# Staging the columns of the first eight shells inside the matrix's unused quarter, with one ring for the rest

### What does this kernel compute?

```python
# x: (8, 2048, 128), adj: (2048, 2048), W: (128, 128), all float32
h = jnp.maximum(layernorm(x), 0.0)
A_norm = relu((adj + adj.T) * 0.5)
D = sum(A_norm, axis=1)
d = where(D > 0, D ** -0.5, 0.0)
L_norm = eye(N) - d[:, None] * A_norm * d[None, :]
out = x + relu(einsum('nm,bmo->bno', L_norm, einsum('bnf,fo->bno', h, W)))
```

### What was edited?

The two rings become one of the same size, 87 blocks, which holds all rows and the columns of shells 8 to 15. The columns of shells 0 to 7 go, in float32, into 16 slots of four blocks in rows 8 to 15, columns 1024 to 2047 of `mat`, where the kernel writes nothing of the matrix before shell 8. Shells 0 to 7 instead of 0 to 3 come in pieces; a column piece waits only for the transposes of the piece 16 before it. The written-out orders of TensorE, VectorE, ScalarE and GpSimd are replaced by others that hold the same steps.

```diff
-    ROWS, COLS, XLN, DIAG = 55, 32, 4, 3
-    PIECED, BANKS, ACT_HI = 4, 4, 16
+    RING, XLN, DIAG, BANKS = 87, 4, 3, 4
+    EARLY, ACT_HI = NB // 2, 16
...
+    place, after, at = {}, {}, 0
+    for k in range(NB):
+        for kind, n in (("row", NB - k), ("col", NB - 1 - k if k >= EARLY else 0)):
+            if n == 0:
+                continue
+            if at + n > RING:
                 at = 0
...
+            over = [u for u, (o, size) in place.items() if o < at + n and at < o + size]
+            after[kind, k] = [max((j for kd, j in over if kd == which), default=-1) for which in ("row", "col")]
+            place[kind, k] = (at, n)
             at += n
...
         def col_part(k, j, n=1):
 
-            o = (ROWS + col_at[k] + j - k - 1) * P
-            return stage[:, o:o + n * P]
+            if k >= EARLY:
+                o = (place["col", k][0] + j - k - 1) * P
+                return stage[:, o:o + n * P]
+            slot = (t_before[k] + (j - k) // BPC) % NB
+            o = N // 4 + (j - k) % BPC * P
+            return mat_floats[:, EARLY + slot // 2, slot % 2, o:o + n * P]
...
+            def place_free(kind, k):
+
+                row, col = after[kind, k]
+                if row >= 0:
+                    sp.wait_ge(lo_done, row + 1)
+                    sp.wait_ge(diag_done, row + 1)
+                if col >= 0:
+                    sp.wait_ge(adjT_ready, t_before[col + 1])
...
             def load_pieces(k):
+                place_free("row", k)
                 for i, (j, n) in enumerate(blocks_of(k)):
-                    if i == 0:
-                        row_free(k)
-                        col_free(k)
                     load_row(k, j, n, piece_here[k][i])
+                    c = t_before[k] + i - NB
+                    if c >= 0:
+                        pe_done = max(q for q in range(NB) if t_before[q] <= c)
+                        sp.wait_ge(adjT_ready, t_before[pe_done + 1])
                     if j == k:
                         load_col(k, k + 1, n - 1, piece_here[k][i])
                     else:
                         load_col(k, j, n, piece_here[k][i])
-                    if i == 1:
+                    if i == 1 and k < XLN:
                         load_xln(k)
 
-            for k in range(PIECED):
+            for k in range(EARLY):
                 load_pieces(k)
-            for k in range(PIECED, NB):
+            for k in range(EARLY, NB):
                 load_shell(k)
...
-            "T0.0 W12 T0.1 W12 T0.2 W12 T0.3 W10 T1.0 W14 T1.1 W28 T1.2 M0.0 M0.1 M0.2 T1.3 T2.0 C0 "
-            "M0.3 T2.1 P0.0 P0.1 T2.2 T2.3 P0.2 T3.0 P0.3 T3.1 C1 M1.0 M1.1 M1.2 P1.0 T3.2 M1.3 T3.3 "
...
+            "T0.0 W12 T0.1 W12 T0.2 W12 T0.3 W10 T1.0 W14 T1.1 W28 T1.2 M0.0 T1.3 M0.1 M0.2 T2.0 C0 "
+            "M0.3 P0.0 T2.1 T2.2 T2.3 P0.1 P0.2 T3.0 P0.3 T3.1 C1 M1.0 M1.1 T3.2 M1.2 P1.0 M1.3 T3.3 "
```

More of the change, by code:

```diff
@@ L47, in gnn_kernel @@
     assert F == P and B % 2 == 0 and NB % BPC == 0
[L50 to L54, removed]
+    place, after, at = {}, {}, 0
[4 more added lines that the diff above has]
+            if at + n > RING:
                 at = 0
-            first.append(at)
-            over = [j for j in range(k) if first[j] < at + n and at < first[j] + blocks[j]]
-            last.append(max(over, default=-1))
+            over = [u for u, (o, size) in place.items() if o < at + n and at < o + size]
+            after[kind, k] = [max((j for kd, j in over if kd == which), default=-1) for which in ("row", "col")]
+            place[kind, k] = (at, n)
             at += n
[L60 to L64, removed]
     def blocks_of(first):
@@ L89, in gnn_kernel @@
         mat = sb("mat", [P, NB, 2, N], F16)
-        stage = sb("stage", [P, STAGE], F32)
+        stage = sb("stage", [P, RING * P], F32)
         xln = sb("xln", [P, XLN, 2, F], F32)
@@ L138, in gnn_kernel @@
         w_here = sem("w_here")
-        shell_here = [sem(f"shell_here{k}") for k in range(PIECED, NB)]
+        shell_here = [sem(f"shell_here{k}") for k in range(EARLY, NB)]
         xln_here = [sem(f"xln_here{s}") for s in range(XLN)]
-        piece_here = [[sem(f"piece_here{k}_{i}") for i in range(NCH)] for k in range(PIECED)]
+        piece_here = [[sem(f"piece_here{k}_{i}") for i in range(len(blocks_of(k)))] for k in range(EARLY)]
         adjT_ready = sem("adjT_ready")
@@ L195, in gnn_kernel @@
         mat_words = mat.bitcast(U32)
+        mat_floats = mat.bitcast(F32)
         tp_words = tp.bitcast(U32)
@@ L202, in row_part @@
         def row_part(k, j, n):
-            o = (row_at[k] + j - k) * P
+            o = (place["row", k][0] + j - k) * P
             return stage[:, o:o + n * P]
         def col_part(k, j, n=1):
-            o = (ROWS + col_at[k] + j - k - 1) * P
-            return stage[:, o:o + n * P]
+            if k >= EARLY:
[4 more added lines that the diff above has]
+            return mat_floats[:, EARLY + slot // 2, slot % 2, o:o + n * P]
         def transfers(k):
@@ L276, in load_shell @@
             def load_shell(k):
-                row_free(k)
-                load_row(k, k, NB - k, shell_here[k - PIECED])
+                place_free("row", k)
+                load_row(k, k, NB - k, shell_here[k - EARLY])
                 if k + 1 < NB:
-                    col_free(k)
-                    load_col(k, k + 1, NB - 1 - k, shell_here[k - PIECED])
-                if k < XLN:
-                    load_xln(k)
+                    place_free("col", k)
+                    load_col(k, k + 1, NB - 1 - k, shell_here[k - EARLY])
             def load_pieces(k):
+                place_free("row", k)
                 for i, (j, n) in enumerate(blocks_of(k)):
-                    if i == 0:
-                        row_free(k)
-                        col_free(k)
                     load_row(k, j, n, piece_here[k][i])
+                    c = t_before[k] + i - NB
+                    if c >= 0:
+                        pe_done = max(q for q in range(NB) if t_before[q] <= c)
+                        sp.wait_ge(adjT_ready, t_before[pe_done + 1])
                     if j == k:
@@ L386, in _ @@
             variances(3)
-            variances(4)
             roots(3)
             g_neg2(3)
+            variances(4)
+            roots(4)
             variances(5)
-            roots(4)
-            g_neg2(4)
             roots(5)
             variances(6)
+            g_neg2(4)
+            roots(6)
             g_neg2(5)
             variances(7)
-            roots(6)
+            g_neg2(6)
             roots(7)
             variances(8)
-            g_neg2(6)
             roots(8)
+            g_neg2(7)
             variances(9)
-            g_neg2(7)
+            variances(10)
             roots(9)
             g_neg2(8)
-            variances(10)
             g_neg2(9)
@@ L409, in _ @@
             variances(11)
+            g_neg2(10)
             roots(11)
-            g_neg2(10)
             variances(12)
@@ L477, in sums @@
                 r = row_part(k, j, n)
-                if k < PIECED:
+                if k < EARLY:
                     dve.wait_ge(piece_here[k][i], 32)
                 elif i == 0:
-                    dve.wait_ge(shell_here[k - PIECED], 16 * transfers(k))
+                    dve.wait_ge(shell_here[k - EARLY], 16 * transfers(k))
                 dve.wait_ge(adjT_ready, t_before[k] + i + 1)
@@ L573, in _ @@
             sums(0, 0)
+            statistics2(0)
+            aggregate2(0)
             sums(0, 1)
@@ L576, in _ @@
             sums(0, 3)
-            statistics2(0)
-            aggregate2(0)
             sums(1, 0)
@@ L585, in _ @@
             lo_half(0, HALF, NB)
+            diagonal(0)
             sums(1, 1)
             sums(1, 2)
-            diagonal(0)
+            sums(1, 3)
             statistics2(1)
-            sums(1, 3)
             aggregate2(1)
+            sums(2, 0)
+            diagonal_lo(0)
+            add_colsums(0)
             g_lo2(0)
[L593 to L596, removed]
             degree(1)
             positive(1)
+            diagonal(1)
+            statistics2(2)
             sums(2, 1)
+            gains2(1)
             aggregate2(2)
-            diagonal(1)
-            gains2(1)
             shifts2(1)
@@ L606, in _ @@
             lo_half(1, 2, NB)
+            g_lo2(1)
             sums(3, 0)
-            g_lo2(1)
             sums(3, 1)
+            diagonal_lo(1)
             add_colsums(1)
-            diagonal_lo(1)
+            lo_half(2, 3, NB)
             degree(2)
+            sums(3, 2)
+            sums(3, 3)
+            positive(2)
             statistics2(3)
-            positive(2)
-            lo_half(2, 3, NB)
             gains2(2)
             shifts2(2)
-            sums(3, 2)
+            add_colsums(2)
@@ L619, in _ @@
             aggregate2(3)
[L620 to L625, removed]
             degree(3)
             positive(3)
-            aggregate2(4)
             sums(4, 0)
```

(265 more changed lines are left out.)

### What does the profiler show before the change?

One profiled execution on the slowest core, in us unless ns is written; L12 is line 12 of the kernel. 1 busy time (PEld: TensorE's weight loads), 2 busy tenths in 40 slices (PEclk: granted clock), 3 DMA queues, 4 the chain that ended last, 5 costly groups with the idle time before them and its releaser, 6 DMA issues.

```text
span 417.9 us, 7111 instructions
## 1 busy us (share of the span) xinstructions
PE 401.1 (96%) x2672; PEld 218.6 (52%) x2672; DVE 168.4 (40%) x586; ACT 138.3 (33%) x324; POOL 109.8 (26%) x122
## 2 busy tenths in 40 slices
PE   5987899999999999999999999999999999999996
PEld 4854786555444444444444444444444444444475
DVE  1897799863006500480047103640066004800002
ACT  1799599965210411041103111131104110411121
POOL 0142144453204510342004410451045102420120
PEclk9999899999999999999999999999999999999999
DMA  7997991007510113001400140012101140010001
GB/s 233 330 314 253 323 292 43 25 15 218 160 30 2 48 48 104 2 25 52 125 2 25 50 125 0 25 50 79 46 0 50 40 112 2 25 52 25 25 27 51
DMA packets 57897, 36.07 MB, mean 86 GB/s; under 512 B 1936, under 2 KB 55056, under 8 KB 57872
## 3 DMA queue, kind: packets, MB, share of 16 engines
q1 hardware_dynamic: 54608, 34.15, 27.8%
q10 hardware_dynamic: 3264, 1.57, 1.4%
HBM read 27.33 MB, written 8.39 MB: 85 GB/s over the span
## 4 chain that ended last, share of the span: by engine, by line
PE 58%; DVE 20%; POOL 7%; SPq 4%; DMA 4%; ACT 3%; issue 3%; POOLq 0%; ACTq 0%; DVEq 0%
PE acc L1137 16%; PE acc L1139 16%; PE acc L1138 16%; DVE stage L815 7%; DVE stats L803 5%; POOL rstd L442 4%; DMA stage<-in_adj_dram 4%; PE acc L1237 3%; SPq L265 2%; POOL inv L368 2%; DVE mv L808 2%; PE tp L1144 2%; DVE stage L795 2%; PE tp L1145 1%; PE tp L1146 1%
## 5 line engine op out<-in xcount | busy, mean ns | idle before, releaser
L1137 PE MATMUL acc<-mat,g 128*128 128x512 f16 x496 | 188.0, 379 | 0.3 <-ACT mat L881 0.3
L1139 PE MATMUL acc<-mat,g 128*128 128x512 f16 x496 | 188.0, 379 | 0.0
L1138 PE MATMUL acc<-mat,g 128*128 128x512 f16 x496 | 188.0, 379 | 0.0
L795 DVE SCALAR_TENSOR_TENSOR stage<-stage,acc 128x512 f16<-128x512 f16 x31 | 21.2, 685 | 190.6 <-ACT stage L1041 190.6
L1139 PEld LDWEIGHTS acc<-mat,g 128*128 128x128 f16 x496 | 48.5, 98 | 58.5
L1137 PEld LDWEIGHTS acc<-mat,g 128*128 128x128 f16 x496 | 48.5, 98 | 52.0 <-ACT mat L881 0.5
L1138 PEld LDWEIGHTS acc<-mat,g 128*128 128x128 f16 x496 | 48.5, 98 | 51.1
L434 POOL TENSOR_TENSOR stage<-stage 128x512 f32<-128x512 f32 x31 | 45.0, 1452 | 85.7 <-ACT stage L1050 85.7
L1050 ACT ACTIVATE stage<-tp,y_out 128x128 f32<-128x128 f32 x124 | 35.4, 369 | 88.3 <-PE tp L1146 85.5
L1041 ACT ACTIVATE stage<-acc 128x512 f16<-128x512 f32 x31 | 18.6, 601 | 86.9 <-PE acc L1139 85.7
L815 DVE TENSOR_SCALAR stage<-stage,mv,gain 128x128 f32<-128x128 f32 x96 | 30.7, 393 | 22.6 <-POOL gain L444 22.6
(11 more groups left out here) (67 smaller groups left out, 345.3 us busy)
## 6 DMA issues: line engine op xcount, KB each, us to landing
stage<-in_x_dram SPq DMA_DIRECT2D x16, 512.0 KB, 5.0
out_dram<-stage SPq DMA_DIRECT2D x31, 256.0 KB, 2.3
stage<-in_adj_dram SPq DMA_DIRECT2D x24, 256.0 KB, 5.6
stage<-in_adj_dram SPq DMA_DIRECT2D x8, 192.0 KB, 5.6
xln<-in_x_dram ACTq DMA_DIRECT2D x12, 128.0 KB, 3.8
stage<-in_adj_dram SPq DMA_DIRECT2D x2, 704.0 KB, 6.0
stage<-in_adj_dram SPq DMA_DIRECT2D x2, 640.0 KB, 9.5
stage<-in_adj_dram SPq DMA_DIRECT2D x2, 576.0 KB, 12.2
```

What stands on the lines that cost most here:

```text
L795: nc.vector.scalar_tensor_tensor(out=u16[:, j % 2, 1], in0=u16[:, j % 2, 0], scalar=U_DOWN, in1=acc[:, j, :], op0=ALU.mult, op1=ALU.subtra ...
L1137: nc.tensor.matmul(acc[:, j, :], g[:, par, m, 0, :], mat[:, m, 0, cols], start=(m == 0), stop=False)
L1138: nc.tensor.matmul(acc[:, j, :], g[:, par, m, 1, :], mat[:, m, 0, cols], start=False, stop=False)
L1139: return nc.tensor.matmul(acc[:, j, :], g[:, par, m, 2, :], mat[:, m, 1, cols], start=False, stop=(m == NB - 1))
```

### What were the times without the change?

| | |
|---|---|
| median of three runs | 418.43 us (418.4 to 421.09) |
| the profiled execution's own time | 419.74 us |
| its span | 417.9 us |
| TensorE busy | 401.1 us (96%) |
| VectorE busy | 168.4 us (40%) |
| ScalarE busy | 138.3 us (33%) |
| GpSimd busy | 109.8 us (26%) |
| read from memory, written | 27.33 MB, 8.39 MB |

### Faster or slower?

Change in run time: -1.1%.

The changed kernel takes 414.59 us (413.93 to 415.58) against 418.9 us for the kernel before on the same chips, a ratio of 0.9894 with a 95% interval of 0.9859 to 0.9928. Measured a second time in a larger set it took 414.22 us against 418.41 us, a ratio of 0.9898 (0.9881 to 0.9915). So the gain is about 4.2 us.

The account below looks back on a forecast made before the run. TensorE bounds the steady loop; TensorE, VectorE and ScalarE together pace the transfer-fed build. Counting 4.1 us for 40 to 50 us with its clock, plus half a microsecond, gave 4.6 us less: 413.8 us, between 410.8 and 417.2 us.

Parts of the forecast that it names:

- the room: Staging in the build: with 87 blocks, rows of shells 0 to 5 fit without wait, ending the 231 GB/s transfer dip.
- 0.5 us of the rest: Build, 20 to 50 us: half a microsecond counted from TensorE's idle time outside the 40 to 50 us stretch.
- the first term: Build, 40 to 50 us: TensorE's idle time of 2.86 us, counted as saved.
- the second: Build, 40 to 50 us: clock lost by TensorE at 0.83 of full speed, 1.2 us, counted as saved.
- the third: Build, 20 to 50 us: half a microsecond of TensorE's other idle time, counted as saved.
- the 4.6 us counted: Whole kernel: total predicted saving, 4.1 us from the 40 to 50 us stretch with its clock plus half a microsecond.
- The clock term: Build, 40 to 50 us: granted clock of 0.83 costs TensorE 7.14 x 0.17 = 1.2 us, counted as saved.
- The strongest way to the other side: Build: VectorE and ScalarE bound it, TensorE waits for them instead of data, smaller transfers cost SyncE more; 419.5 us.

### Why was the prediction nearly right in size and partly wrong in its steps?

**The main cause of the gain is that adjacency data comes in time for the transposes, and under the old orders the room in the staging alone brings the greater part of it.** With the new places alone, orders and whole shells as before, the kernel took 415.53 us against 418.45, 2.9 of the some 4.2 us of the whole change. The wait of 5.6 us for a diagonal on SyncE, the dip of the transfers to 231 GB/s and TensorE's stall of 3.07 us at 40 us were gone with it. The forecast was 413.8 us, from 2.9 us of TensorE's idle time, 1.2 us of lost clock and 0.5 us of the rest. The new places alone gave as much as the first term; the second is hardly in the medians, and the third cannot be told apart in the runs. That the gain of 4.2 us lies near the 4.6 us counted is in part luck, as the next paragraphs show. The ratio of 0.9894 (0.9859 to 0.9928) doesn't settle whether the kernel is faster by over 1%, the case that was given a chance of 0.55.

**The shell was the wrong one.** The prediction said that the row of shell 3, the first that does not fit in 55 blocks, waits for the diagonal of shell 0. So the code has it, but that diagonal was done in time: SyncE's timeline shows shell 3 issued almost without a wait. The long wait was shell 5's, for the diagonal of shell 2, which ended at 33.25 us; shell 5 was issued at 33.32. The size of the wait was read rightly, since it came from the view of waits and not from the count of blocks.

**Room and pieces stand in for each other under the old orders.** The prediction gave all to the room. Pieces alone, in the old rings, took 416.95 us, 1.5 us less than before, since TensorE no longer waited for all 21 blocks of shell 5. Room alone gave 2.9 us, and room with pieces 415.83 us, no more than room alone. So the stall had two causes in series, a late issue and a semaphore for the whole shell, and the removal of either ends it. The room has some 1.4 us more; that this is because the transfers also end earlier fits the traces (259 GB/s between 50 and 60 us against 337 with pieces alone, where TensorE waits another 0.96 us for data), and no run tested it by itself.

**The clock term was sized from an execution that is not the median one.** The prediction took 1.2 us from a granted clock of 0.83 between 40 and 50 us; in finer stretches the loss is 1.7 us. But that stands in the profiled execution, 419.74 us at a mean granted clock of 0.994. Of 30 further executions of the kernel before, the nine with a mean clock of 0.994 or less have a median of 419.35 us, and the other 21, at 0.997 or more, one of 418.24 us. The size of the term is right for an execution that pays it, 1.1 us between these medians, but the median run did not pay it, so its removal is hardly in the 4.2 us; it can account for much of what the two profiles differ by beyond that (5.8 us). No trace of the executions at the higher clock was kept, so that TensorE stalled in them as in the profiled one is not shown. In the kernel with whole shells and new orders most executions pay it: nine at a mean clock of 0.996 or less took 417.44 to 418.19 us, three at 1.0 took 415.77 to 416.62 us.

The Trainium skill tells of a related chain in "TensorE: Matmul & The Clock Gate", section "HAM oscillation — how this bites in real kernels": a wait for a transfer throttles TensorE, and the work after it starts at the lower clock. The trace agrees in part: after 3.07 us of idle time the granted clock was 0.52 and 0.62 in the two stretches from 44 to 48 us, but the work did not start at it, since from 42 to 44 us, where TensorE was busy again for 1.14 us, the clock was 1.00.

**The orders were given nothing, and they carry about 1.4 us on top.** The whole change stands at a ratio of 0.9898 (0.9881 to 0.9915), places and pieces with the old orders at 0.9931 (0.9905 to 0.9957). The traces show it too: with the old orders the build's result is taken up at 93.74 us, with the new ones at 91.79 us. By luck these 1.4 us stand where the clock term of 1.2 us stood in the sum, so that the total is nearer than its parts. The two intervals touch, so the size of this term is not settled to better than about a microsecond, and which of the four engines' orders brings it was not tried.

**The parts need each other, which a sum of terms cannot show.** The new orders alone, in the old rings, took 424.26 us against 418.45, slower by 5.8 us: they ask for shell 4 before it has landed (TensorE idles 2.70 us); the new order of VectorE has the diagonal of shell 2 behind the first addition of shell 4, so it ends at 37.35 us instead of 33.25, SyncE waits 9.4 us for it before it can issue shell 5, and TensorE 4.54 us for shell 5. With the new places but whole shells they took 417.63 us against 418.41. Of the combinations that were run, they bring time only with places and pieces: 414.22 us. Under them and with the new places the pieces are worth 3.4 us in the medians, of which the clock has a part (the executions without its loss took 415.77 to 416.62 us), under the old orders nothing. The new orders with pieces in the old rings were not run.

**The strongest way to the other side did not come.** TensorE was not held up by VectorE or ScalarE in place of the data: in the changed kernel its waits for VectorE in the first 90 us sum to 1.2 us in four places, none longer than 0.4 us. VectorE is busy 9.50 of 10 us and ScalarE 9.59 between 40 and 50 us, so these two are now near their own limit in that stretch, though no run tested how near.

Why a late row also delays columns whose place is free is seen on SyncE's queue, where both stand one behind the other. The place of shell 5's columns had only to wait for the transposes of shell 3, the last of which began at 30.77 us in the kernel before; they were issued at 33.69 us, right behind the row that waited until 33.32 us. The Trainium skill says in "DMA: Bandwidth & Descriptors", section "Anatomy of one DMA — SWDGE (gpsimd) path", that DMA engines do not wait on semaphores and the wait happens on the issuing sequencer. The section is about DMAs issued by GpSimd; the trace of these, issued by SyncE, fits it.

### What carries over to other kernels?

Find which transfer the long wait belongs to by counting issues in the queue's timeline, and ask of each stall for two things, when the data was issued and how much of it the consumer's semaphore covers. A written-out order can be good or bad depending on when the data arrives: look in it for a step that frees staging and stands behind one that needs data still to come, and try an order together with the placement it goes with before judging either. Before a clock loss goes into a sum, see whether the median execution has it or only the profiled one.

### What did the runs show that was not expected?

A late transfer feeds on itself where the place of the next one is freed by the work that waits: two stalls of 2.70 and 4.54 us with a wait of 9.4 us on SyncE, from orders that, with data in time, save 1.4 us. And the mean granted clock differs from execution to execution of one kernel, with some 1 to 2 us between them: 0.994 or less in nine of 30 of the kernel before, and in the kernel with the new places, whole shells and new orders 0.996 or less in nine of twelve.
